# First maxima from differences for all heads over both score tiles, with their keys loaded first and the dense products behind the weighing

## The diff under test

The start no longer runs the first half step's code. It makes 44 jobs of four products: for both sides of the array (two heads) a product with the difference of the keys into a score tile, and one with the second half of the keys into a ring bank. ScalarE applies the relu to the first, VectorE joins both. 32 jobs cover the first half step, 12 the 48 tiles of lead. The keys are split by group of heads rather than by half, and the differences and second halves of the first group are stacked first, then the queries, then the rest. The first normalisation and the first splits go from GpSimd to VectorE; the second query projection, the values and the dense products of batch 0 stand in the start. In all later half steps the dense products move from between the two score products to behind the weighing, and from duos 1, 3, 5, 7 to 2, 4, 6, 8; other jobs move by a duo.

```diff
-        JOB_DUOS = [[1, 3, 5, 7, 10, 12], [1, 3, 6, 9]]
+        JOB_DUOS = [[2, 4, 6, 8, 11, 13], [1, 3, 7, 9]]
...
+        START = [(0, g, st, i) for g in range(2) for st in range(NST) for i in range(2)]
+        FIRST_ROWS = len(START)
+        START += [(1, 0, st, i) for st in range(LEAD // 8) for i in range(2)]
+        START_DENSE = {5: 2, 9: 3}
+        START_ROWS = FIRST_ROWS + 4
+        START_STATS = FIRST_ROWS + 5
...
-            half_step(0, 0, True, None, None, True, False)
             half_step(0, 1, True, (0, 0), None, False, True)
...
-            sp.wait_ge(s_ks, NA)
+            sp.wait_ge(s_kx, 3)
+            stack_start_differences()
             sp.wait_ge(s_ones, 4)
+            stack_keys(0, 1, s_kd)
+            sp.wait_ge(s_split, 2)
+            for g in range(2):
+                load_queries(0, 0, g)
+            sp.wait_ge(s_kx, 6)
+            stack_keys(1, 1, s_ke)
+            stack_differences()
             for oc in range(2):
-                stack_keys(oc)
-            sp.wait_ge(s_kx, 3)
-            stack_differences()
-            sp.wait_ge(s_split, 2)
-            load_queries(0, 0, 0)
+                stack_keys(oc, 0, s_kf)
+            sp.wait_ge(s_mm, 2 * SIDES * (FIRST_ROWS // 2))
+            stack_lead_differences()
...
+            def start_maxima(j, at):
+                hh, g, st, i = START[j]
+                pair = 2 * g + i
+                if j in (0, FIRST_ROWS // 2, FIRST_ROWS):
+                    pe.wait_ge(s_load[hh][g], LOADS)
+                queries = [qstack[hh][side * SIDE:side * SIDE + KS, pair, st * P:(st + 1) * P] for side in range(SIDES)]
+                for side in range(SIDES):
+                    rows = slice(side * SIDE, side * SIDE + KS)
+                    if j > 1:
+                        pe.wait_ge(s_relu, 2 * (j - 2) + side + 1)
+                    pe.matmul(score_ps[j % 2][:, side * BANK:(side + 1) * BANK], queries[side],
+                              start_diff[rows, pair, :], start=True, stop=True).then_inc(s_mm, 1)
+                for side in range(SIDES):
+                    rows = slice(side * SIDE, side * SIDE + KS)
+                    ps = bank(0, at[side], s_mx, 0, 2 * j + side + 1)
+                    pe.matmul(ps[:, :], queries[side], kstack[rows, hh * PAIRS + pair, BANK:2 * BANK],
+                              start=True, stop=True).then_inc(s_mm, 1)
...
+            for a in range(NA):
+                do_job(0, 0, "project", a, 1, a)
+            for n, to in VALUE_JOBS[1:]:
+                project_values(n, to)
...
+            for k in range(2):
+                do_job(0, 0, "dense", k, None, (None, 1)[k])
+            pe.wait_ge(s_qr, 4)
+            pe.wait_ge(s_dense, 2)
+            pe.wait_ge(s_kd, 2 * STACKED)
+            for j, at in enumerate(start_plan()):
+                if j == FIRST_ROWS:
+                    pe.wait_ge(s_ke, 3 * STACKED)
+                if j in START_DENSE:
+                    do_job(0, 0, "dense", START_DENSE[j], None, None)
+                if j == START_ROWS:
+                    turn_maxima(0, 0, at["rows"])
+                start_maxima(j, at)
+            pe.wait_ge(s_dense, 4)
+            pe.wait_ge(s_kf, 3 * STACKED)
...
                     if att:
                         scores(b, hh, att, 2 * d, at["first"])
-                    if job:
-                        do_job(b, hh, *job, at["job"])
+                    if "between" in at:
+                        do_job(b, hh, *job, at["between"])
                     if att:
                         scores(b, hh, att, 2 * d + 1, at["second"])
...
                         weigh(*(last if d < 2 else att), (d // 2 - 1) % QUADS, d % 2)
+                    if "behind" in at:
+                        do_job(b, hh, *job, at["behind"])
...
+            def take_start_differences(j):
+                for side in range(SIDES):
+                    wait(act, s_mx, 2 * (j - 1) + side + 1)
+                    act.wait_ge(s_mm, 2 * SIDES * j + side + 1)
+                    nc.scalar.activation(start_excess[side], score_ps[j % 2][:, side * BANK:(side + 1) * BANK],
+                                         ACT.Relu).then_inc(s_relu, 1)
...
+            def join_start(j, at):
+                hh, g, st, i = START[j]
+                for side in range(SIDES):
+                    h = side * PAIRS + 2 * g + i
+                    dve.wait_ge(s_mm, 2 * SIDES * j + SIDES + side + 1)
+                    dve.wait_ge(s_relu, 2 * j + side + 1)
+                    join(ring[at[side]][:, :], start_excess[side], mx[:, hh, st, h, 1:2])
```

More of the change, by code:

```diff
@@ L138, in attention_block @@
         wq_sb = probs[:, 6, BANK:2 * BANK].rearrange("p (c o) -> p c o", c=IC)
-        key_proj = [base_new[:, a, :].rearrange("p (o t) -> p o t", o=2) for a in range(NTH)]
+        key_proj = base_new[:, :, :].rearrange("p o (a t) -> p o a t", a=NTH)
         key_parts = [base_cur[:, :, :], fin[:, :, :]]
@@ L243, in attention_block @@
         AGGREGATE_DUO = 23
[L245 to L248, removed]
+        KEY_JOBS = ring_order([(n % 2, n // 2) for n in range(2 * NTH)], 0)
+        VALUE_JOBS = ring_order([(n,) for n in range(NTC // 2)], len(KEY_JOBS))
+        SCALE_BANK = (len(KEY_JOBS) + len(VALUE_JOBS)) % RING
+        STACKED = SIDES * len(KTERMS) * 16
         assert all(len(j) % 2 == 0 for j in JOBS) and TILES == 4 * DUOS
@@ L281, in attention_block, with start_plan, eased, made @@
         DIFFS, REDS = differences(TILES - 1), reductions(TILES - 1)
+        START = [(0, g, st, i) for g in range(2) for st in range(NST) for i in range(2)]
[4 more added lines that the diff above has]
+        START_STATS = FIRST_ROWS + 5
+        assert START_ROWS < len(START)
+        def start_plan():
+            banks, bank = [], -(1 + SIDES * len(START)) % RING
+            for j in range(len(START)):
+                at = {}
+                for what in ("rows", 0, 1):
+                    if what != "rows" or j == START_ROWS:
+                        at[what] = bank % RING
+                        bank += 1
+                banks.append(at)
+            assert bank % RING == 0
+            return banks
+        MORE = SIDES * len(START) - (DIFFS + differences(LEAD - 1))
+        def eased(hh, n):
+            return hh * DIFFS + differences(n) + MORE
+        def made(hh, n):
+            return hh * REDS + reductions(n) - MORE
+        def duo_job(hh, some, d):
+            return JOBS[hh][JOB_DUOS[hh].index(d)] if some and d in JOB_DUOS[hh] else None
         def plan(hh, some, rows_duo):
@@ L287, in plan @@
                 at = {}
-                for what in ("first", "job", "second"):
-                    if what != "job" or (some and d in JOB_DUOS[hh]):
+                job = duo_job(hh, some, d)
+                for what in ("first", "between", "second", "behind"):
+                    if {"between": job and job[0] != "dense", "behind": job and job[0] == "dense"}.get(what, True):
                         at[what] = tile % 2
@@ L339, in load_x, with stack_keys @@
                 sp.dma_start(xin[:, :, :, :], x[b].rearrange("(a p j) c -> p a j c", p=P, j=J)).then_inc(s_xin, 16)
-            def stack_keys(oc):
+            def stack_keys(oc, th, landed):
+                keys = slice(th * BANK, (th + 1) * BANK)
                 for side in range(SIDES):
@@ L345, in stack_keys, with stack_start_differences, stack_lead_differences @@
                         row = side * SIDE + r * DH
-                        sp.dma_start(kstack_f[row:row + DH, oc * PAIRS:(oc + 1) * PAIRS, :],
-                                     key_parts[term][side * SIDE:(side + 1) * SIDE, oc, :]).then_inc(s_kd, 16)
+                        sp.dma_start(kstack_f[row:row + DH, oc * PAIRS:(oc + 1) * PAIRS, keys],
+                                     key_parts[term][side * SIDE:(side + 1) * SIDE, oc, keys]).then_inc(landed, 16)
+            def stack_start_differences():
+                for side in range(SIDES):
+                    for r, term in enumerate(KTERMS):
+                        row = side * SIDE + r * DH
+                        sp.dma_start(start_diff[row:row + DH, :, :].bitcast(FP32),
+                                     diff_parts[term].bitcast(FP32)[side * SIDE:(side + 1) * SIDE, 0, :]
+                                     ).then_inc(s_kd, 16)
+            def stack_lead_differences():
+                for pair in range(2):
+                    for side in range(SIDES):
+                        for r, term in enumerate(KTERMS):
+                            row = side * SIDE + r * DH
+                            sp.dma_start(start_diff[row:row + DH, pair, :].bitcast(FP32),
+                                         diff_parts[term].bitcast(FP32)[side * SIDE + pair:(side + 1) * SIDE:PAIRS, 1, :]
+                                         ).then_inc(s_ke, 16)
             def stack_differences():
@@ L395, in gather, with load_rows @@
```

(128 more changed lines are left out.)

183 lines of the change are left out of this document (103 added, 80 removed).

## The program it belongs to

```python
xn = _layernorm(x, axis=-1)
q = relu(xn @ Wq_w.T + Wq_b)
k = relu(keys @ Wk_w.T + Wk_b)
v = relu(values @ Wv_w.T + Wv_b)
score = einsum('bhsd,bhtd->bhst', qh, kh) / sqrt(DH)
attn = softmax(score, axis=-1)
a = einsum('bhst,bhtd->bhsd', attn, vh)          # heads turned back to rows
w = (weights >= 0.0) * 2.0 - 1.0
y = clip(einsum('bsi,oi->bso', xn, w) * scale + bias, -100, 100)
return x + (a + xn) + y
```

## Where the time went without the edit

| | before |
|---|---|
| median of 3 runs | 2987.23 us |
| lowest, highest | 2986.78, 3273.99 us |
| profiled execution, its own time | 2987.29 us |
| its span in the trace | 2985.5 us |
| PE busy | 2868.4 us (96%) |
| DVE busy | 2378.6 us (80%) |
| ACT busy | 2412.4 us (81%) |
| POOL busy | 993.9 us (33%) |
| granted TensorE clock, 70 to 120 us | 0.50 |
| granted TensorE clock, 220 to 260 us | 1.00 |

### Its profile

The page is one execution under the profiler, slowest core; times in us unless marked ns, Lnnn a source line. Parts: engine busy times, 40 slices in busy tenths (PEclk is TensorE's granted clock), DMA queues, the critical chain, the costliest instruction groups (busy, mean ns, idle before and its releaser), DMA issues.

```text
span 2985.5 us, 61169 instructions
## 1 busy us (share of the span) xinstructions
PE 2868.4 (96%) x17860; PEld 1209.5 (41%) x17860; DVE 2378.6 (80%) x4559; ACT 2412.4 (81%) x2889; POOL 993.9 (33%) x1007
## 2 busy tenths in 40 slices
PE   5999999999999999999999999999999999999996
PEld 3444444444444444444444444444444444444331
DVE  4788888878888887888888788888888888888740
ACT  1158888888888888888888888888888888888796
POOL 5232414433242343323234332433423243342101
PEclk7579999999999999999999999999999999999998
DMA  7001212121121221112122112112111212211111
GB/s 125 25 30 35 66 58 61 62 58 37 60 66 54 62 65 53 41 61 63 56 62 66 46 42 67 57 61 62 59 50 45 67 53 66 62 55 40 45 48 41
DMA packets 76823, 166.65 MB, mean 56 GB/s; under 512 B 28067, under 2 KB 32166, under 8 KB 74502
## 3 DMA queue, kind: packets, MB, share of 16 engines
q1 hardware_dynamic: 76550, 163.01, 18.8%
HBM read 36.71 MB, written 17.83 MB: 18 GB/s over the span
## 4 chain that ended last, share of the span: by engine, by line
PE 66%; issue 14%; DVE 9%; ACT 7%; POOL 2%; DMA 1%; SPq 1%; DVEq 0%; ACTq 0%; POOLq 0%
PE ring L542 25%; PE value_ps L520 24%; PE score_ps L506 13%; DVE mx L775 7%; ACT probs L663 6%; PE score_ps L571 1%; PE score_ps L573 1%; PE score_ps L575 1%; POOL base_new L881 1%; DVE stats L800 1%; POOL fin L881 1%; DMA kdiff<-qstack 1%; DVE excess L771 1%; ACT excess L679 0%; POOL dense L971 0%
## 5 line engine op out<-in xcount | busy, mean ns | idle before, releaser
L775 DVE TENSOR_REDUCE mx<-ring 128x1 f32<-128x512 f32 x3072 | 1981.4, 684 | 406.7 <-PE ring L542 392.9
L663 ACT ACTIVATE probs<-score_ps 128x1024 f32<-128x1024 f32 x2048 | 2001.0, 1025 | 318.5 <-PE score_ps L506 305.2
L542 PE MATMUL ring<-kstack,qstack 48*128 48x512 f32 x3584 | 1218.5, 477 | 26.2 <-DVE mx L775 9.7
L520 PE MATMUL value_ps<-probs,vones 128*32 128x512 f32 x8192 | 1094.7, 606 | 0.8 <-ACT probs L663 0.3
L542 PEld LDWEIGHTS ring<-kstack,qstack 48*128 48x128 f32 x3584 | 562.9, 188 | 1059.8 <-DVE mx L775 997.5
L506 PE MATMUL score_ps<-qstack,kstack 51*128 51x512 f32 x4096 | 822.1, 427 | 36.3 <-ACT probs L663 28.8
L506 PEld LDWEIGHTS score_ps<-qstack,kstack 51*128 51x128 f32 x4096 | 409.2, 186 | 262.2 <-ACT probs L663 233.0
L881 POOL TENSOR_TENSOR dense<-dense,affine 128x512 f32<-128x512 f32 x128 | 164.6, 1286 | 867.7 <-ACT dense L712 866.5
L771 DVE CUSTOM_DVE_ANT_0 excess<-ring,excess 128x512 f32<-128x512 f32 x512 | 353.8, 691 | 77.2 <-PE ring L542 71.1
L679 ACT ACTIVATE excess<-ring 128x512 f32<-128x512 f32 x512 | 307.0, 600 | 116.8 <-PE ring L542 98.9
L520 PEld LDWEIGHTS value_ps<-probs,vones 128*32 128x32 f32 x8192 | 161.5, 108 | 296.0 <-issue 287.8
(11 more groups left out here) (76 smaller groups left out, 1290.0 us busy)
## 6 DMA issues: line engine op xcount, KB each, us to landing
qstack<-parts SPq DMA_DIRECT2D x768, 64.0 KB, 2.5
fin<-taken SPq DMA_DIRECT2D x256, 128.0 KB, 2.9
xin<-x SPq DMA_DIRECT2D x16, 1024.0 KB, 8.4
base_cur<-base_new SPq DMA_DIRECT2D x16, 1024.0 KB, 7.0
fin<-recip SPq DMA_DIRECT2D x32, 512.0 KB
out<-fin SPq DMA_DIRECT2D x32, 512.0 KB, 2.6
qstack<-proj SPq DMA_DIRECT2D x256, 12.0 KB
kstack<-base_cur SPq DMA_DIRECT2D x8, 256.0 KB, 12.1
```

What stands on the lines that cost most here:

```text
L520: mm = pe.matmul(value_ps[h4 * 32:(h4 + 1) * 32, :], vones[:, 2 * tp + c, hh * HALF + side * PAIRS + 2 * g + j, :, :], probs[:, q % 2 * GR ...
L542: pe.matmul(ps[:, :], qstack[nh][rows, pair, st * P:(st + 1) * P], keys, start=True, stop=True).then_inc(s_mm, 1)
L663: nc.scalar.activation(probs[:, q % 2 * GROUP + u % GROUP, :], score_ps[src][:, :], ACT.Exp, scale=EXP_SCALE).then_inc(s_probs, 1)
L775: nc.vector.tensor_reduce(most, src[:, :], AX.X, ALU.max).then_inc(s_mx, 1)
```

## A guess before measuring

In the start VectorE set most of the old pace and TensorE at its low clock would set the new one. 2987 us less 33 (shorter stretch), 10 (earlier begin) and 17 (later batches) gave 2927 us, range 2900 to 2960.

## Timing with the edit

The kernel now needs 2.9% less time.

The changed kernel takes 2899.32 us (median of 4 runs, 2895.25 to 2905.98), the kernel before 2987.07 us beside it. The ratio is 0.9709, with a 95% interval of 0.9695 to 0.9724: faster by 2.9%. One of the four runs of the kernel before took 3273.99 us; it counts as slow and is left out of the ratio.

What follows compares the result with a forecast made beforehand.

Steps and rivals of the forecast that it cites:

- All three terms of the sum: Savings forecast: 33 us in the stretch of first maxima, 10 us from its earlier begin, 17 us in later batches.
- The shorter stretch of first maxima, forecast 33 us: Start, first maxima tile to first score product: 84 us in all against 117, with TensorE then setting the pace.
- "some 8" us: Start: time added to TensorE's 76 us for two dense products, turned maxima and the handoffs.
- 76 for TensorE: Start: 176 products of 512 columns, one every 0.43 us at TensorE's low clock, take about 76 us.
- The earlier begin, forecast 10 us: Start: the first maxima tile comes 10 us earlier, as fewer loads must have landed, despite work put ahead on TensorE.
- The begin of 53 us: Start: the first maxima tile was put at 53 us instead of 63.6.
- The later batches, forecast 17 us: Later batches: 17 us of TensorE's idle time before dense products goes, as behind the weighing the score tile is free.
- 23.3 us of idle time before the dense product: Later batches: TensorE idle 23.3 us in 58 cases until ScalarE freed a score tile; 17 us counted as gain.
- The other side: Later batches: ScalarE waits 1.5 us for the dense copy in 60 places, 90 us lost, about 3034 us; slower 0.03.

## Review

### Why the prediction was right, and why its sum was too small

The prediction was 2927 us with a range of 2900 to 2960 and about even chances for over and under 2%. The direction held. The measured 2899.3 us is 28 us below the forecast and 0.7 us under the lower end of the range, and single runs took 2895 to 2906 us. All three terms of the sum were too small.

**Main cause.** 60 of the 87 us come from the start: the stretch of first maxima (all that are made before the first exponentials) is 44.5 us shorter, since VectorE takes them in 88 instructions instead of 154, and it begins 19.5 us earlier (the way to the next batch then grew by 3.7 us). With VectorE put back to one instruction for each tile in three of four tile pairs (154 in the start) the kernel was 22 us slower than the changed one, with VectorE busy 20.00 of 20 us; with the first maximum waiting for all keys it was 26 us slower. The later batches brought the other 26.5 us: the kernel before with the dense products alone moved, behind the weighing and by a duo (a duo is two score tiles), was 18 us faster, and with the projections alone moved by a duo 9 us faster.

**The shorter stretch of first maxima, forecast 33 us, measured 44.5.** That the 154 VectorE instructions set the old pace and that 88 would lift it was right, and it is worth 26 of the 44.5 us. Some 8 more are VectorE's old wait for a ring bank, and some 10 are jobs that left the stretch; both are read from the two traces and not isolated by a run.
What set the new pace was a chain of handoffs, which the forecast had put, with two dense products and the turned maxima, into "some 8" us: join, relu into the freed buffer, join, 1.50 us a round. Two buffers for each side instead of one made the kernel another 11 us faster (2889 us). At 3.00 us for 8 tiles the 22 rounds take 66 us, where the forecast had 76 for TensorE. It had counted a join at 0.69 us, its length in the row; with two buffers they begin 0.61 us apart.

**The earlier begin, forecast 10 us, measured 19.5.** It was right that the order of the loads moves the begin: with the first maximum waiting for all keys it came at 68.89 instead of 44.09 us. The begin of 53 us was a guess with no sum behind it; what it had wrong is the cost of the work put ahead on TensorE. In the changed kernel the begin follows ScalarE's copy of the second dense product (43.40 to 44.00 us), for which the program makes TensorE wait, so the products moved ahead of it set the begin. In the kernel before, TensorE waited in this preparation for GpSimd's splits of 2.9 and 3.2 us, and the granted clock fell; after, VectorE makes the same splits in 0.69 and 1.23 us. The windows view of the kernel before (us, then busy time and instructions of PE, PEld, DVE, ACT and POOL, the granted clock, the DMA share, GB/s):

```profile
20.00:30.00 10.00, 3.03 (x17) 2.26 (x16) 9.62 (x7) 1.02 (x1) 9.92 (x7) 0.71 0.38 56
30.00:40.00 10.00, 4.81 (x11) 3.34 (x12) 3.86 (x2) 1.71 (x2) 9.92 (x5) 0.50 1.05 118
```

and of the kernel after:

```profile
20.00:30.00 10.00, 10.00 (x40) 6.70 (x38) 8.02 (x13) 4.79 (x7) 0.00 (x0) 1.00 0.84 114
30.00:40.00 10.00, 10.00 (x37) 5.88 (x36) 2.95 (x4) 1.94 (x4) 0.00 (x0) 1.00 1.07 133
```

TensorE was busy 7.8 of 20 us and its granted clock fell to 0.50; now it is busy throughout and the clock stays at 1.00, so the second projection, the values and the dense products that were moved ahead of the first maximum run in time that was idle, and end at 43 us. That this faster preparation gave the 9.5 us beyond the forecast is read from the two traces, and no run isolated it. The 19.5 us themselves are of one execution of each kernel: in three other kernels with the same preparation as the kernel before (those with only jobs moved to other duos or behind the weighing) the first maximum came at 66.5, 66.5 and 68.1 us, not at 63.6.

**The later batches, forecast 17 us, measured 26.5.** Two errors: a reason that did not hold, and a term left out. The forecast read 23.3 us of idle time before the dense product as TensorE's. Asked for each part of TensorE alone, the trace gives 22.9 us in 56 cases to the weight loads (PEld), which run ahead of the products, and 0.3 us in 2 cases to the products themselves. After the change this idle time is 47.0 us, all of it the weight loads', and the pair of duos is shorter, 6.05 against 6.3 us. So the reason given, that the score tile is free behind the weighing, did not hold, and that the dense products' move alone was worth 18 us where 17 were forecast is luck. With only the duo changed the kernel gained 3 us, so the place in the order is what counts, some 15 us. That TensorE's own wait for a freed score tile fell (21.0 to 9.5 us between 300 and 2700 us) is not it either: it fell just as far with the duos alone. What differs between the kernel with the duos alone and the one with the dense products behind the weighing as well is ScalarE's wait for the tile on which it applies the relu, 54.9 us in 96 cases against 20.9 in 44, for which 32.4 us of waiting for the dense product came in. That this exchange makes the 0.23 us per pair (6.30 against 6.07) is argued from the traces, and no run isolated it. And the projections' move by a duo, 9 us, was not counted at all.

**The other side** of the forecast, 90 us lost and some 3034 us in all, did not come. It supposed ScalarE would wait 1.5 us for each dense product; it waits 0.6 (34.0 us in 56 cases between 300 and 2700 us), and the pair of duos is shorter all the same.

**What was not counted.** GpSimd's normalised rows are now late: TensorE stands 3.12 us before the next batch's first turn, and the way from the first score product to it grew by 3.7 us.

### What to carry to other kernels

Before naming TensorE the next limit, look which rows of the array the products use: two that use different halves overlap, and the step must be read between the starts of such products, not of full-height ones. When a stage is shortened by joining instructions, count the handoffs round each buffer beside the busy times: here the single buffer set the new pace, and a second one took a job from 1.50 to 1.22 us. An idle time in front of a weight load is no loss until the product behind it starts late, so the products' own idle time is read apart from it; and a job moved within a pipelined loop is tried with its place and its position in the order apart, since only the length of the cycle tells which one pays.

### What the runs showed of the hardware

The granted clock fell while the profile still shows TensorE busy for more than half of the time. The windows view of the kernel after:

```profile
40.00:45.00 5.00, 4.27 (x28) 3.39 (x27) 0.69 (x1) 2.22 (x4) 2.87 (x2) 1.00 0.42 114
45.00:47.00 2.00, 1.01 (x7) 0.45 (x4) 1.33 (x5) 1.45 (x4) 1.92 (x2) 1.00 0.30 108
47.00:49.00 2.00, 1.29 (x5) 0.51 (x5) 1.65 (x5) 1.26 (x3) 1.92 (x2) 1.00 0.97 169
49.00:51.00 2.00, 1.96 (x6) 0.89 (x5) 1.65 (x6) 1.68 (x4) 1.86 (x3) 0.52 1.05 121
```

From 10 to 44 us TensorE ran projections, turns and dense products almost without a pause at 1.00; then came 48-row products that waited for VectorE (busy 1.01 and 1.29 of 2 us), and from 49 to 51 us the clock was 0.52, then 0.50 through the first maxima of this kernel and of the three kernels made from it (VectorE back to 154 instructions, the wait for all keys, two buffers). It was not what limited this stretch: at the same 0.50 TensorE made 68 products in 20 us with the second buffers, where it had made 56.

At that clock two 48-row products in different halves of the rows take the time of one full-height product: two began every 0.43 us (69.46, 69.89, 70.31), and the full-height ones of the kernel before began one by one 0.43 us apart (31.96, 32.39). The busy time of TensorE does not show that room, with 18.90 us for the 56 products and 19.08 us for the 68.

A join is listed with 0.69 us and the next one begins 0.61 us after it; a reduction is listed with 0.68 us and the next begins 0.60 us later. The sum of busy times overstates such a row of instructions by an eighth: 88 joins are 54 us by their starts, and 61 by their lengths.
